# A fused attention and two-layer transformer on one Trainium2 core: where the norm's factor and offset go, when layer weights are split, and the order of loads and of the last FFN

## The chip, the cores and the metric

The kernel runs on one core of a Trainium2 chip. Its metric is the device time of one execution in microseconds (us). Five engines work side by side, each through its own instruction stream, and meet at semaphores: PE (matrix products), DVE (VectorE), ACT (ScalarE), POOL (GpSimd) and SP, which here only issues DMAs.

## The reference

`x` is 8 sequences of 512 tokens with 256 features, fp32. It is normalized to `xn`. One attention block gives `s` from `xn`, two transformer layers give `g`, and the output is `x + s * g`.

```python
xn = _layernorm(x)
s = attn(xn, w_q, w_k, w_v)        # 1 head of 256, rotary, causal, softmax over 512
for l in range(2):                  # the layers, on xn
    h = shift_token(x); q, k, v = split(h @ wqkv)          # 8 heads of 64
    q = l2norm(q) * qs; k = l2norm(k) * ksc; q, k = rotary_xpos(q, k)
    x = x + local_attention(q, k, v) @ wo                   # window of 128, look back one
    h = shift_token(x)
    h = (h - mean) / sqrt(var + 1e-5) * ln_g + ln_b
    h = h @ w1 + b1; a, gate = split(h)                     # 2 x 682 columns
    x = x + (a * gelu(gate)) @ w2 + b2
out = x0 + s * silu(x)
```

## The kernel before

All products are made in fp32 quality out of "fp32r" halves: an operand is split into a high part (a rounding copy by ACT) and a low part (operand minus high part, on DVE or POOL), and three products (high x high, high x low, low x high) are summed in PSUM. So every weight of a layer has to be loaded raw, split by ACT (`high_...`) and then by DVE (`low_...`) before PE can use it. The order of work on each engine is written out by hand, as a `step(i, ...)` per pass.

**The attention block** (lines 205 to 670) is a pipeline over the 8 sequences: pass `i` projects sequence `i` (front) and does softmax and values of sequence `i-1` (back); pass 0 has a front only, pass 8 a back only. Before it, wq, wk, wv are transposed by PE and split. SP issues, in this order (lines 289 to 302): x of sequence 0, ident, the three weights, the rotary tables and the mask, then all small tensors of the layers (38 DMAs, `load_small`), wo, w2 and wqkv of layer 0; then per pass the next x (line 307), once the current one is normalized, and the store of `s` (line 310). w1 shares its buffer with the tables and x, so it is loaded in the last pass. DVE waits for the mask (line 451) ahead of everything. In a pass DVE's `statistics(i+1)` stands before the rotations, and ACT's `norm(i+1)` before the copies of the later projections that free PE's banks. POOL multiplies the layers' rotary tables by the norm scales (line 324) before its first pass. In the last pass ACT and DVE split wqkv, w1, wo and w2. At the end all engines meet.

**The layers block** (lines 673 to 1434) has passes 0 to 16. Pass `i` runs the attention of item `i` (items 0 to 7 are layer 0, 8 to 15 layer 1) beside the feed-forward network (FFN) of item `i-1`. 15 passes (1 to 15) hold both, pass 0 attention only, pass 16, the last FFN, has its own order (lines 1139 to 1160 for DVE, 957 to 975 for ACT, 1355 to 1374 for PE) and interleaves the turning back of all outputs (`turned_back`: 4 transpositions, then ACT's silu, then DVE's `combine`, which multiplies by `s`, adds `x` and lets SP store). Pass 8 is the turn: it uses layer 1's attention weights and layer 0's FFN weights for the last time, so the weights of layer 1 are split in it.

In a pass PE projects four token tiles (`project(i, t)`, three banks each: q, k, v; four PSUM banks in a ring). It may write bank `3t+c` only when DVE has turned, or ACT copied, the one four before. DVE rotates q and k of a tile (lines 1038 and 1044, `turned`), sums squares (1048), and has the FFN's norm between: `less_mean` in rotate 0, `sum_squares` (1128) before rotate 1, `normalize` (1134) between rotate 1 and rotate 2. ACT's `high_f` (955) and POOL's `low_f` (827) split the result, PE's `hidden` (1260) uses it. POOL adds (805) and scales (812) the rotated tiles in between. After the norms of tile 3 ACT changes its table and does the gelus.

The norm's factor `ln_g` and offset `ln_b` are folded into w1 and b1: w1 is split as `w1 * g` (lines 154 and 163), and `b1 + w1' b` is made by 44 products of one column (`b1_products`, line 197) and one addition on DVE (line 202).

Of the kernel before, what the change touches and what calls it, by code (L numbers as in the profile page):

```python
# [14 lines left out]
P = 128  # L15
# [53 lines left out]
class Weights:  # L69
# [4 lines left out]
    def __init__(self, ctx, nc, io):  # L74
# [17 lines left out]
        self.b1raw = sb("b1raw", [P, LAYERS, W1T])  # L92
# [5 lines left out]
        names = ("wq_in0 wq_in1 w1_in small tabs w1pad w2pad wo_in wo_hi wo_lo w2_in w2_hi w2_lo b1pad wq_hi wq_lo w1_hi w1_lo b1_ps b1_sb").split()  # L98
# [23 lines left out]
    def load_small(self, sp, scl, scls):  # L122
# [3 lines left out]
        for l in range(LAYERS):  # L126
# [11 lines left out]
            for s in range(2):  # L138
                full = b1[s * HID:s * HID + HFULL * P].rearrange("(j p) -> p j", p=P)
                sp.dma_start(self.b1raw[:, l, s * HFULL:(s + 1) * HFULL], full, allow_slow_non_contiguous=True).then_inc(small, 16)  # L140
                rest = b1[s * HID + HFULL * P:(s + 1) * HID].rearrange("(p j) -> p j", j=1)
                sp.dma_start(self.b1raw[s * GATE0:s * GATE0 + HREM, l, 2 * HFULL:W1T], rest, allow_slow_non_contiguous=True).then_inc(small, 16)
# [4 lines left out]
    def high_wqkv(self, act, layer, stage, k):  # L147
        act.wait_ge(self.S[f"wq_in{k}"], 16 * (layer + 1))
        act.activation(self.wq_hi[:, k, :], stage[:, k, :], ACT.Copy).then_inc(self.S["wq_hi"], 1)

    def high_w1(self, act, layer, stage, k):
        act.wait_ge(self.S["w1_in"], 64 * (layer + 1))
        act.wait_ge(self.S["small"], self.SMALL)
# [3 lines left out]
    def low_wqkv(self, dve, layer, stage, k):  # L157
        dve.wait_ge(self.S["wq_hi"], KD * layer + k + 1)
        dve.tensor_tensor(self.wq_lo[:, k, :], stage[:, k, :], self.wq_hi[:, k, :].bitcast(F32), ALU.subtract).then_inc(self.S["wq_lo"], 1)
# [32 lines left out]
    def b1_products(self, pe, layer, stage, ps):  # L192
        pe.wait_ge(self.S["w1_in"], 64 * (layer + 1))
        pe.wait_ge(self.S["small"], self.SMALL)
        for j in range(W1T):
            for k in range(KD):
                last = pe.matmul(ps[:, j:j + 1], stage[:, k, j * P:(j + 1) * P], self.bcol[:, layer, k:k + 1], start=(k == 0), stop=(k == KD - 1))
        last.then_inc(self.S["b1_ps"], 1)

    def b1_columns(self, dve, layer, ps):  # L200
        dve.wait_ge(self.S["b1_ps"], layer + 1)
        dve.tensor_tensor(self.b1col[:, layer, :], ps[:, 0:W1T], self.b1raw[:, layer, :], ALU.add).then_inc(self.S["b1_sb"], 1)


def attention_block(nc, outer, io, W, xT, ident, identb, ones, epsc):
# [4 lines left out]
    with ctx:  # L210
# [18 lines left out]
        stage1 = tables[:, 0:KD * W1T * P].rearrange("p (k n) -> p k n", k=KD)  # L229
# [32 lines left out]
        names = ("id_in id_bf consts w_in c_in w_tr w_hi w_lo x_in0 bn agg lnv rstd xn xT_ps xT_hi xT_sb xT_lo "  # L262
# [10 lines left out]
        def pipeline(e, step):  # L273

            step(0, True, False)
            with e.Fori(1, B - 1) as i:
                step(i, True, True)
            step(B - 1, True, True)
# [9 lines left out]
        def _(sp):  # L288
            sp.dma_start(x_in[:, :, :], x_v[0]).then_inc(S["x_in0"], 16)
            for j, w in enumerate(("wq", "wk", "wv")):  # L290
                if j == 0:
                    sp.dma_start(ident[:, :], io["ident"]).then_inc(S["id_in"], 16)
                sp.dma_start(wraw[:, KD * j:KD * (j + 1), :], io[w].rearrange("(k p) d -> p k d", p=P)).then_inc(S["w_in"], 16)
# [3 lines left out]
            W.load_small(sp, scl, scls)  # L297
            W.load_wo(sp, 0)
            sp.wait_ge(WS["w2pad"], 1)
            W.load_w2(sp, 0)  # L300
            sp.wait_ge(S["w_tr"], 3)
            W.load_wqkv(sp, 0, stage_q)

            def step(i, front, back):
                if has_next(i, front):
                    ge(sp, S["xn"], i + 1)
                    sp.dma_start(at(x_in[:, :, :].unsqueeze(1), 0), x_v[bass.ds(i + 1, 1)].rearrange("b p t d -> p b t d")).then_inc(S["x_in0"], 16)
                if back:
                    ge(sp, S["o_sb"], TT * i)
                    sp.dma_start(s_v[bass.ds(i - 1, 1)].rearrange("b p t d -> p b t d"), O[:, :, :].unsqueeze(1)).then_inc(S["out_dma"], 16)  # L310
                if isinstance(i, int) and i == B - 1:
                    W.load_w1(sp, 0, stage1)
# [4 lines left out]
        def _(pool):  # L317
            pool.wait_ge(S["c_in"], 48)

            pool.wait_ge(WS["small"], W.SMALL)  # L320
            for l in range(LAYERS):
                for tab, s in ((W.cosT, scl), (W.sinT, scls)):
                    rows = tab[:, l].rearrange("p t j d -> p t (j d)")
                    pool.tensor_tensor(rows, rows, s[:, l].rearrange("p j d -> p (j d)").unsqueeze(1).broadcast_to([P, TT, 2 * DH]), ALU.mult).then_inc(WS["tabs"], 1)

            def step(i, front, back):
                if front:
                    for t in range(TT):
# [7 lines left out]
                        pool.tensor_tensor(dst[:, :, :, 1], src[:, :, :, 0], tab[:, :, :, 1], ALU.mult).then_inc(S["t2_done"], 1)  # L336
            pipeline(pool, step)

        @block.scalar
        def _(act):  # L340
# [42 lines left out]

            def step(i, front, back):
# [8 lines left out]
                if not front:  # L393
                    W.high_wqkv(act, 0, stage_q, 0)
# [8 lines left out]
                if not front:  # L403
# [1103 lines left out]
```

## Time and profile before

| what | value |
|---|---|
| runs | 1488.77 us median of 3 (1487.1 to 1489.69) |
| the profiled execution | 1489.53 us, its span 1487.7 us, TensorE clock 0.98 of full |
| busy | PE 1399.3 us (94%), DVE 961.0 (65%), ACT 850.7 (57%), POOL 752.6 (51%) |
| chain that ended last | PE 72%, ACT 6% |
| DMA | 33.28 MB, 22 GB/s over the span |
| splitting a weight on DVE | w1 1.6 us each of two, wo 1.2, wqkv 1.7 each of two |
| a rotary table product on POOL | 1.28 us, four of them |

Busy shares are averages over stages that differ. What a change is worth is read where it acts: in the waits of PE, and in the timeline around them. "PE waits" are times in which PE's queue was held by a semaphore; idle time of an engine that nobody waits for costs nothing.

### The profile page before, as it was taken

The numbers are of one execution on the slowest core, as the hardware profiler recorded it, in microseconds if no ns is written. First come the engines' busy times: TensorE is split into PE (matmuls) and PEld (weight loads), VectorE is DVE, ScalarE is ACT, GpSimd is POOL, SyncE is SP. The second block draws the span as 40 slices with busy tenths as digits, with TensorE's granted clock in tenths as the row PEclk, the third lists the DMA queues.
The fourth block names the chain that finished last, engine by engine and source line by source line (L and its number), as shares of the span: only waits on it lengthen the run. The fifth ranks groups of instructions, "written<-read, shape, count | busy, mean of one in ns | idle before, by whom it ended". The sixth has DMA issues, their size and how long they took to land.

```text
span 1487.7 us, 24262 instructions
## 1 busy us (share of the span) xinstructions
PE 1399.3 (94%) x7828; PEld 1065.6 (72%) x7828; DVE 961.0 (65%) x2664; ACT 850.7 (57%) x2174; POOL 752.6 (51%) x514
## 2 busy tenths in 40 slices
PE   3999997899999999999999999999999999999967
PEld 2777775677777777777676767777777777777746
DVE  2676666576767676767676767666666666666646
ACT  1555554565656565656556564747474747474743
POOL 2342325374747474747474644747474747474700
PEclk9899998999999999999999999999999999999989
DMA  6101120000000000000001010000000000000064
GB/s 196 43 28 56 43 66 1 1 1 1 0 0 0 0 0 0 0 0 0 0 1 44 15 58 1 1 0 0 0 0 0 0 0 0 0 0 0 0 195 143
DMA packets 35239, 33.28 MB, mean 22 GB/s; under 512 B 8364, under 2 KB 32896, under 8 KB 35200
## 3 DMA queue, kind: packets, MB, share of 16 engines
q1 hardware_dynamic: 35200, 32.79, 6.9%
q8 instruction: 21, 0.34, 0.1%
q14 instruction: 18, 0.15, 0.0%
HBM read 24.39 MB, written 8.39 MB: 22 GB/s over the span
## 4 chain that ended last, share of the span: by engine, by line
PE 72%; ACT 6%; issue 3%; DVE 1%; POOL 1%; DMA 1%; ACTq 0%; SPq 0%; DVEq 0%; POOLq 0%
PE l_psF L1260 9%; PE l_ring L1234 9%; PE l_psP L1234 8%; PE l_ring L1260 7%; PE l_ring L1329 7%; PE l_psP L1313 7%; PE l_psF L1347 6%; PE l_psS L1270 4%; PE l_psS L1282 4%; ACT l_att L936 4%; PE l_psF L1299 4%; PE l_ring L1270 2%; PE l_psS L1299 2%; PE l_psF L1245 1%; PE l_psF L1241 1%
## 5 line engine op out<-in xcount | busy, mean ns | idle before, releaser
L805 POOL TENSOR_TENSOR l_att<-l_att 128x1024 f32<-128x1024 f32 x64 | 154.2, 2409 | 320.8 <-DVE l_att L1044 320.8
L852 POOL TENSOR_TENSOR l_att<-l_att,l_rinv 128x1024 f32<-128x1024 f32 x64 | 121.1, 1893 | 67.2 <-DVE l_rinv L1101 67.2
L821 POOL TENSOR_TENSOR l_u_lo<-l_att,l_u_hi 128x512 fp32r<-128x512 f32 x90 | 115.4, 1291 | 58.5 <-ACT l_u_hi L911 58.5
L916 ACT ACTIVATE l_att<-l_psP 128x384 f32<-128x384 f32 (+1 forms) x128 | 70.1, 548 | 130.5 <-PE l_psP L1313 130.5
L1106 DVE COPY l_att<-l_psP 128x384 f32<-128x384 f32 (+1 forms) x128 | 78.9, 616 | 83.7 <-PE l_psP L1313 81.7
L1313 PE MATMUL l_psP<-ident,l_att 128*128 128x128 f32 x896 | 125.8, 281 | 2.2 <-DVE l_att L1106 1.5
L1313 PEld LDWEIGHTS l_psP<-ident,l_att 128*128 128x128 f32 x896 | 99.7, 143 | 32.3 <-issue 30.1
L812 POOL TENSOR_TENSOR l_att<-l_att,l_rn 128x1024 f32<-128x1024 f32 x64 | 121.5, 1911 | 0.0
L936 ACT ACTIVATE l_att<-l_psF,l_nb 128x256 f32<-128x256 f32 x256 | 117.6, 483 | 0.0
L1094 DVE CUSTOM_DVE_ANT_0 l_psF<-l_psF,w_mask 128x256 f32<-128x256 f32 x256 | 101.2, 458 | 25.2 <-issue 25.2
L1329 PE MATMUL l_ring<-l_att 128*64 128x256 f32 (+1 forms) x1024 | 111.5, 360 | 1.4 <-ACT l_att L916 1.4
L936 ACT ACTIVATE l_att<-l_psS,l_nb 128x128 f32<-128x128 f32 (+1 forms) x256 | 104.5, 431 | 3.2 <-DVE l_nb L1094 2.8
L1329 PEld LDWEIGHTS l_ring<-l_att 128*64 128x64 f32 x1024 | 68.2, 137 | 51.7 <-issue 17.6
L1058 DVE SCALAR_TENSOR_TENSOR l_att<-l_psF,w_b,l_att 128x512 f32<-128x512 f32 x45 | 33.8, 751 | 108.3 <-ACT l_att L903 108.3
L1094 DVE CUSTOM_DVE_ANT_0 l_psS<-l_psS,w_mask 128x128 f32<-128x128 f32 (+1 forms) x256 | 83.6, 389 | 19.7 <-issue 19.5
L869 ACT ACTIVATE l_att<-l_ring 128x512 f32<-128x512 f32 x64 | 38.1, 595 | 96.6 <-PE l_ring L1234 96.6
L1234 PE MATMUL l_psP<-w_wq_hi,l_hhi 128*128 128x512 f32 x192 | 87.8, 457 | 0.0
L1260 PE MATMUL l_psF<-l_fhi,w_w_hi 128*128 128x512 f32 x192 | 80.7, 420 | 7.0 <-DVE l_flo L1145 7.0
L1234 PE MATMUL l_ring<-w_wq_hi,l_hhi 128*128 128x512 f32 x192 | 76.9, 401 | 7.3 <-POOL l_hlo L816 6.3
L335 POOL TENSOR_TENSOR a_t<-a_raw,a_tables 128x256 f32<-128x256 f32 x32 | 29.0, 907 | 107.7 <-ACT a_raw L348 107.7
L1299 PE MATMUL l_psF<-l_att 64*128 64x256 f32 x512 | 72.5, 402 | 9.5 <-ACT l_att L936 9.5
L1048 DVE TENSOR_REDUCE l_ssq<-l_att 128x16 f32<-128x1024 f32 x64 | 77.7, 1214 | 0.0
(202 smaller groups left out, 4064.4 us busy)
## 6 DMA issues: line engine op xcount, KB each, us to landing
a_tables<-in_x SPq DMA_DIRECT2D x8, 512.0 KB, 4.1
scratch_s<-a_o SPq DMA_DIRECT2D x8, 512.0 KB, 3.0
l_att<-in_x SPq DMA_DIRECT2D x8, 512.0 KB, 7.6
l_att<-scratch_s SPq DMA_DIRECT2D x8, 512.0 KB, 8.9
out_dram<-l_att SPq DMA_DIRECT2D x7, 512.0 KB, 5.1
aw_stage<-in_wqkv SPq DMA_DIRECT2D x2, 768.0 KB, 7.1
l_att<-in_wqkv SPq DMA_DIRECT2D x2, 768.0 KB, 5.4
w_w_raw<-in_w SPq DMA_DIRECT2D x2, 640.0 KB
```

What stands on the lines that cost most here:

```text
L805: pool.tensor_tensor(rot[:, t, :], rot[:, t, :], t2[t % 2], ALU.add).then_inc(S["added"], 1)
L812: pool.tensor_tensor(r, r, along(rn[:, t, :], DH), ALU.mult).then_inc(S["rot_done"], 1)
L821: pool.tensor_tensor(U_lo[0:rows, j, :], gate_of(j, attn)[0:rows, :], U_hi[0:rows, j, :].bitcast(F32), ALU.subtract).then_inc(S["u_lo"], 1)
L852: pool.tensor_tensor(pr, pr, along(inv, 2 * P), ALU.mult).then_inc(S["p_done"], 1)
L936: last = act.activation(Pr[u % 3][:, g * 2 * P + c0:(g + 1) * 2 * P], ps[:, g * 2 * P + c0:(g + 1) * 2 * P], ACT.Exp, bias=nb[:, u % 3, g: ...
L1094: last = dve.tensor_tensor_reduce(out=block, in0=block, in1=maskT[:, c0:2 * P], scale=1.0, scalar=3e38, op0=ALU.add, op1=ALU.min, accum_ou ...
L1234: last = pe.matmul(proj_of[(3 * t + c) % 4], a[:, k, t * P:(t + 1) * P], w[:, k, c * INNER:(c + 1) * INNER], start=(m == 0), stop=(m == 3 ...
L1260: last = pe.matmul(hidden_of[j % 2][bank], w[:, k, tile * P:(tile + 1) * P], a[:, k, :], start=(m == 0), stop=(m == 3 * KD - 1))
L1270: last = pe.matmul(down_of[c], w[:, k, c * P:(c + 1) * P], u[:, k, :], start=(k == 0 and m == 0), stop=(k == HT - 1 and m == 2))
L1299: last = pe.matmul(ps[:, par * 512 + tt * 2 * P + c0:par * 512 + (tt + 1) * 2 * P], QT[rows, pair, t * P:(t + 1) * P], KT[rows, pair, max( ...
L1313: last = pe.transpose(psP[:, dst:dst + P], Pr[u % 3][:, src:src + P], ident[:, :])
L1329: last = pe.matmul(ring[pair % 2][rows, t * P:t * P + w], V[:, t, h * DH:(h + 1) * DH], PT[:, par, t * 2 * P:t * 2 * P + w], start=(t == 0 ...
```

## The change

- The norm's factor and offset are applied to the activations: DVE's `normalize` is, per half, a product with factor and inverse deviation together and then an addition of the offset, with a semaphore `scaled` between. w1 is split as it is; `b1_products` and `b1_columns` are gone and b1 is loaded straight into its columns.
- w1 of layer 0 gets a buffer of its own. SP issues the second x first, then all weights and small tensors of layer 0 (w1 and w2 last), all in pass 0. The wait for tables and mask on DVE moves behind the split of wq, wk, wv; PE waits for each of these weights by itself.
- Layer 0's wqkv is split in pass 6 of the attention block (now by q, k and v columns), w1 and wo in pass 7, w2 in pass 8. POOL scales the tables in pass 8.
- In the turn, wo of layer 1 is split between the units of the softmax instead of before them; DVE makes w1's low parts after the units, and w2's after `h_ready`. PE waits for wqkv by thirds.
- In the last FFN, DVE sums the squares before `combine(1)`, PE turns back outputs 9 to 13 before `hidden`, ACT their silus before the gelus, `combine(5)` moves into the loop over hidden tiles.

```diff
-    def high_wqkv(self, act, layer, stage, k):
+    def high_wqkv(self, act, layer, stage, c):
+        for k in range(KD):
+            act.wait_ge(self.S[f"wq_in{k}"], 16 * (layer + 1))
+        cols = slice(c * INNER, (c + 1) * INNER)
+        act.activation(self.wq_hi[:, :, cols], stage[:, :, cols], ACT.Copy).then_inc(self.S["wq_hi"], 1)
...
-        act.activation(self.w1_hi[:, k, :], stage[:, k, :], ACT.Copy, scale=self.gcol[:, layer, k:k + 1]).then_inc(self.S["w1_hi"], 1)
+        act.activation(self.w1_hi[:, k, :], stage[:, k, :], ACT.Copy).then_inc(self.S["w1_hi"], 1)
...
-        dve.scalar_tensor_tensor(out=self.w1_lo[:, k, :], in0=stage[:, k, :], scalar=self.gcol[:, layer, k:k + 1],
-                                 in1=self.w1_hi[:, k, :].bitcast(F32), op0=ALU.mult, op1=ALU.subtract).then_inc(self.S["w1_lo"], 1)
-
+        dve.tensor_tensor(self.w1_lo[:, k, :], stage[:, k, :], self.w1_hi[:, k, :].bitcast(F32), ALU.subtract).then_inc(self.S["w1_lo"], 1)
...
+            def layer_weights():
+                W.load_small(sp, scl, scls)
+                W.load_wo(sp, 0)
+                sp.wait_ge(S["w_tr"], 3)
+                W.load_wqkv(sp, 0, stage_q)
+                W.load_w1(sp, 0, stage1)
+                sp.wait_ge(WS["w2pad"], 1)
+                W.load_w2(sp, 0)
 
             def step(i, front, back):
                 if has_next(i, front):
                     ge(sp, S["xn"], i + 1)
                     sp.dma_start(at(x_in[:, :, :].unsqueeze(1), 0), x_v[bass.ds(i + 1, 1)].rearrange("b p t d -> p b t d")).then_inc(S["x_in0"], 16)
+                if not back:
+                    layer_weights()
...
+            def prepare(i, part):
+
+                if isinstance(i, int) and i == B - 2:
+                    W.high_wqkv(act, 0, stage_q, part)
+                if isinstance(i, int) and i == B - 1:
+                    if part < KD:
+                        W.high_w1(act, 0, stage1, part)
+                    else:
+                        W.high_wo(act, 0)
+                if isinstance(i, int) and i == B and part == 2:
+                    W.high_w2(act, 0)
...
-            dve.wait_ge(S["c_in"], 48)
...
+                if front:
+                    rotate(i, 2)
+                    rotate(i, 3)
+                if isinstance(i, int) and i == B - 2:
+                    for c in range(3):
+                        W.low_wqkv(dve, 0, stage_q, c)
+                if isinstance(i, int) and i == B - 1:
                     for k in range(KD):
                         W.low_w1(dve, 0, stage1, k)
                     W.low_wo(dve, 0)
+                if not front:
                     W.low_w2(dve, 0)
...
+                    act.preload_act_table_set(SILU)
                     high_f()
+                    for n in range(10, 14):
+                        silu(n)
...
+                        if turn and u == 4:
+                            W.high_wo(act, 1)
...
                     for k in range(KD):
-                        last = dve.tensor_tensor(dF[:, k], dF[:, k], psF[:, 0:N], ALU.mult)
+                        dve.scalar_tensor_tensor(out=dF[:, k], in0=dF[:, k], scalar=W.gcol[:, lf, k:k + 1], in1=psF[:, 0:N],
+                                                 op0=ALU.mult, op1=ALU.mult).then_inc(S["scaled"], 1)
+                    for k in range(KD):
+                        ge(dve, S["scaled"], KD * (i - 1) + k + 1)
+                        last = dve.tensor_scalar(dF[:, k], dF[:, k], W.bcol[:, lf, k:k + 1], None, ALU.add)
                     last.then_inc(S["hn_done"], 1)
...
                     less_mean()
                     combine(0)
+                    sum_squares()
                     combine(1)
-                    sum_squares()
                     normalize()
...
-                        if turn and UNITS <= u < UNITS + KD:
-                            W.low_w1(dve, 1, stage1, u - UNITS)
+                        if turn and u == 5:
+                            W.low_wo(dve, 1)
...
                 if turn:
-                    W.low_w2(dve, 1)
+                    for k in range(KD):
+                        W.low_w1(dve, 1, stage1, k)
...
+                if turn:
+                    W.low_w2(dve, 1)
             pipeline(dve, step)
...
-                    for n in range(4, 9):
+                    for n in range(4, 10):
                         turned_back(n)
                     variance(i)
-                    turned_back(9)
+                    for n in range(10, 14):
+                        turned_back(n)
                     for j in range(HT):
                         hidden(i, j, attn)
```

## Rows read from the trace of the kernel before

**Rows 1.** Waits of PE over the whole span: total us, times, longest us.
```profile
PE l_psS L1299 <- ACT l_att L936: 9.9, 16, 2.4
...
PE a_ring L593 <- ACT a_raw L348: 8.8, 1, 8.8
...
PE l_psF L1260 <- DVE l_flo L1145: 7.0, 1, 7.0
PE l_psF L1245 <- DVE l_ffn L1128: 6.9, 1, 6.9
```
**Rows 2.** Timeline of the start, and the landing of the first x (line 289).
```profile
DMA to landing us min/median/max: 3.7/3.7/3.7
...
10.92 1.41 DVE L456 BATCH_NORM_STATS2 a_stats<-a_tables 128x6 f32<-128x256 f32 x4 [9.55 <-DMA a_mask<-in_amask]
...
24.68 15.96 SPq L307 DMA_DIRECT2D a_tables<-in_x  x2
...
33.50 1.41 DVE L456 BATCH_NORM_STATS2 a_stats<-a_tables 128x6 f32<-128x256 f32 x4 [12.12 <-DMA a_tables<-in_x]
...
54.10 1.39 DVE L456 BATCH_NORM_STATS2 a_stats<-a_tables 128x6 f32<-128x256 f32 x4
```
**Rows 3.** Timeline of the attention block's end.
```profile
217.71 0.39 SPq L310 DMA_DIRECT2D scratch_s<-a_o  x1
...
225.07 0.16 DVE L202 TENSOR_TENSOR w_b<-a_psT,w_b1raw 128x11 f32<-128x11 f32 x1
```
**Rows 4.** The turn: timeline, and two stretches (us, busy PE, PEld, DVE, ACT, POOL; PEclk, DMA).
```profile
887.97 5.58 PE L197 MATMUL l_psS<-w_b,l_ffn 128*128 128x1 f32 x44
...
902.25 1.82 DVE L189 TENSOR_TENSOR w_w_lo<-w_w_raw,w_w_hi 128x1280 fp32r<-128x1280 f32 x2 [0.77 <-ACT w_w_hi L183]
...
904.40 0.49 PE L1234 MATMUL l_ring<-w_wq_hi,l_hhi 128*128 128x512 f32 x1
...
906.46 0.69 DVE L1218 TENSOR_SCALAR l_ffn<-xT 128x1024 f32<-128x1024 f32 x1
...
892.00:894.00 2.00, 2.00 (x12) 2.00 (x12) 0.00 (x0) 0.00 (x0) 0.00 (x0) 0.53 0.03 10
...
866.00:868.00 2.00, 2.00 (x11) 1.35 (x8) 0.89 (x6) 0.68 (x4) 1.50 (x1) 0.50 0.03 8
```
**Rows 5.** Timeline of the last FFN and the end.
```profile
1438.45 1.22 DVE L1083 TENSOR_TENSOR xT<-xT,l_att 128x1024 f32<-128x1024 f32 x1 [2.81 <-DMA l_att<-scratch_s]
...
1451.50 0.80 PE L1260 MATMUL l_psF<-l_fhi,w_w_hi 128*128 128x512 f32 x1 [6.98 <-DVE l_flo L1145]
...
1472.93 0.60 PE L1339 MATMUL l_psP<-ident,xT 128*128 128x128 f32 x4
...
1485.04 0.37 SPq L795 DMA_DIRECT2D out_dram<-l_att  x1
```
**Rows 6.** Timeline of a middle pass around the normalization; the other 14 repeat it.
```profile
605.27 1.28 DVE L1134 TENSOR_TENSOR l_ffn<-l_ffn,l_psF 128x512 f32<-128x512 f32 x2
...
606.45 1.90 POOL L812 TENSOR_TENSOR l_att<-l_att,l_rn 128x1024 f32<-128x1024 f32 x1
606.46 0.69 DVE L1038 TENSOR_TENSOR l_att<-l_psP,w_cos 128x512 f32<-128x512 f32 x1
...
608.48 0.40 PE L1234 MATMUL l_psP<-w_wq_hi,l_hhi 128*128 128x512 f32 x1
...
617.57 0.68 DVE L1114 COPY l_att<-l_psS 128x512 f32<-128x512 f32 x1
...
617.92 1.11 PE L1282 MATMUL l_psS<-ident,l_att 128*128 128x128 f32 x8
```
**Rows 7.** Timeline: the same `tensor_scalar` beside POOL and alone (one of POOL's four).
```profile
36.46 0.87 POOL L335 TENSOR_TENSOR a_t<-a_raw,a_tables 128x256 f32<-128x256 f32 x1 [5.69 <-ACT a_raw L348]
36.55 3.52 DVE L468 TENSOR_SCALAR a_xn<-a_tables,a_mv,a_rstd 128x256 f32<-128x256 f32 x4
...
57.98 1.37 DVE L468 TENSOR_SCALAR a_xn<-a_tables,a_mv,a_rstd 128x256 f32<-128x256 f32 x4
```

More of the change, by code:

```diff
@@ L190, in low_w2 @@
         last.then_inc(self.S["w2_lo"], 1)
[L192 to L202, printed above, removed]
 def attention_block(nc, outer, io, W, xT, ident, identb, ones, epsc):
@@ L318, in _, with layer_tables @@
             pool.wait_ge(S["c_in"], 48)
[L320 to L324, printed above, removed]
+            def layer_tables():
+                pool.wait_ge(WS["small"], W.SMALL)
+                for l in range(LAYERS):
+                    for tab, s in ((W.cosT, scl), (W.sinT, scls)):
+                        rows = tab[:, l].rearrange("p t j d -> p t (j d)")
+                        pool.tensor_tensor(rows, rows, s[:, l].rearrange("p j d -> p (j d)").unsqueeze(1).broadcast_to([P, TT, 2 * DH]), ALU.mult).then_inc(WS["tabs"], 1)
             def step(i, front, back):
@@ L418, in step @@
                     out(i, 3)
-                if not front:
-                    for k in range(KD):
-                        W.high_w1(act, 0, stage1, k)
-                    W.high_wo(act, 0)
-                    W.high_w2(act, 0)
                 if front:
@@ L972, in step @@
                     act.preload_act_table_set(SILU)
-                    for n in range(10, 2 * B):
+                    for n in range(14, 2 * B):
                         silu(n)
@@ L998, in step @@
                         high((i + 1) % B, i + 2)
-                    if turn and j == TT:
-                        W.high_wo(act, 1)
                 if attn:
@@ L1014, in step @@
                         if last and u == UNITS + 3:
-                            for k in range(KD):
-                                W.high_wqkv(act, 1, stage, k)
+                            for c in range(3):
+                                W.high_wqkv(act, 1, stage, c)
                     if turn:
@@ L1202, in step @@
                 if last:
+                    for c in range(3):
+                        W.low_wqkv(dve, 1, stage, c)
+                if turn:
                     for k in range(KD):
-                        W.low_wqkv(dve, 1, stage, k)
-                if turn:
-                    W.low_w2(dve, 1)
+                        W.low_w1(dve, 1, stage1, k)
                 if attn:
@@ L1367, in step @@
                     down(i, 0, range(HT))
[L1368 to L1370 removed]
+                    down(i, 1, range(0, 3))
                     turned_back(14)
[L1372 removed]
+                    down(i, 1, range(3, HT))
                     turned_back(15)
                     return
[L1375 to L1376 removed]
                 if attn:
[L1378 removed]
+                    project(i, 0, la if turn or not ffn else None)
                 if attn and ffn:
@@ L1418, in step @@
                             down(i, 1, range(5, HT))
-                        if turn and u == UNITS + 1:
-                            W.b1_products(pe, 1, stage1, psS[:, N:2 * N])
                     if turn:
```

84 lines of the change are left out of this document (28 added, 56 removed).

## The prediction

> **What bounds the kernel now.** I read the waits of PE first, because the page's chain gives PE 72% of the span. PE is busy nearly without a gap, and its long waits are few [rows 1]: 8.8 us in the start, two of 7 us in the last feed-forward (FFN), and in the softmax stretches short ones, 2.4 us at the longest. So there are two questions: what each hole gives back, and whether the change opens a new one in the 15 passes that run an attention and an FFN side by side. The timeline of the start shows why PE stands there [rows 2]: DVE starts its first statistics at 10.92, because it waits for the mask (line 451), although x is issued at 0.75 and lands 3.7 us later; and the second x is issued at 24.68, behind all small loads, wo, w2 and wqkv, so that DVE stands 12.12 us until 33.50 and ACT, waiting for the same statistics, cannot free PE's banks.
>
> **Start.** *First x.* Statistics can begin at 4.5 instead of 10.92, 6.4 us sooner. PE also needs the split weights; their transposes end about 9 by the loads' order, so of the 6.4 some 6.2 arrive. *Second x.* It is issued as soon as the first is normalized, near 8.5, and lands long before it is wanted; PE's 8.8 us go [rows 1]. Together -15. *What is late next.* The layer weights are issued behind the second x: about 22 us of issues (4.81 to 24.7 now, plus four for w1), 9 to 31. The third x waits for SP and lies behind wo, wqkv, w1 and w2, 4.2 MB. Now 3.3 MB land between 22.3 and 33.5 [rows 2], so 4.7 MB land about 41.5. The third statistics, at 54.10 now [rows 2], are wanted at 54.1 - 15 = 39. That gives back 3. **Start: -12**, between -16 (no third stall) and -8 (it costs twice as much).
>
> **End of the attention block.** Now DVE ends with the b1 columns at 225.2, while the last store is issued at 217.71 and lands 3 us later [rows 3]; both engines then meet at the block's end. With the weights split in passes 6 and 7 the store would be last: 4.3 us gained. But DVE gets three subtractions (1.6, 1.6, 1.2 us) behind pass 7's rotations, where it has 3.3 us free, and POOL starts its four table products (1.28 each) at the same moment. Both read two tensors from SBUF; if they take turns, the last pass begins 4 us late. **-0.5**, between -4 and +1.
>
> **Turn** (pass 8). The 44 one-column products take PE from 887.97 to 893.5, and the clock goes to half for the next 6.6 us [rows 4]: PE work of 3.5 us is stretched by 3. Both go: -8.4. Yet the wait for w2's low part stays at the pass's end (line 1428), and DVE now makes it behind `h_ready`. Today it is ready when PE ends the output at 904.3. After the change DVE must first add the output, sum and copy, to 907.1, then split w2 in 1.8 us [rows 4]: PE stands from 904.3 to 909, 4.7 us, and like the holes of 7 us it leaves with a slow clock, +1.5. Queued behind that wait is the whole next pass. Wo's split leaves the place before the first scores, where the 2.4 us wait and the slow clock behind it lie, and goes between the units, where ACT and DVE feed PE closely: an estimate of -2, bounded by that wait on one side and by its 1.2 us plus a POOL instruction of 1.9 on the other. **-4**, between -8 and +2.
>
> **Last FFN.** The sum of squares comes before `combine(1)`, which stood 2.8 us for its load [rows 5]; the 6.9 us wait falls to some 2. Next late: `combine(1)`, still held by its load to 1438.45 and ahead of the normalization until 1440.9. From there factor and offset (2.2 us instead of 1.3), high part (1.1) and low part (1.2) lead to 1445.5, and two transpositions whose silu is behind the high part to 1445.9, instead of 1451.50: -5.6. At the very end the way from 1472.93, where the first output half is done, to the last store at 1485.04 is 12.1 [rows 5]. Four transpositions leave it, and line 1155 no longer holds DVE; what is left is 18 products 0.23 apart, one transposition of 0.5, and the chain of add, transposition, silu, product and sum, 3.7: 8.4, so -3.7. **-9**, between -11 and -6.
>
> **Normalization, 15 passes.** This decides. Two products become two products with the factor (each no shorter) and two additions of a column, 128x512 in SBUF. Alone such an addition costs between 0.34 (the 128x256 `tensor_scalar` of line 468, 1.37 for four) and 0.6. But those same four took 3.52 us at 36.55, where POOL ran four instructions of 0.9 one after the other [rows 7]: each waited for one POOL instruction to end. In every pass POOL starts its scaling of `rot` (1.90 us) at 606.45, and DVE is done with today's two products at 606.46 [rows 6]. So the first addition comes 0.1 us after POOL's start and stands until 608.35; both are through at 609.0. The Trainium skill has a rule for it (SBUF — State Buffer, Who interferes with whom): GpSimd and a DVE instruction in a two-port mode, as `tensor_scalar` can be, take one shared port pair for the whole instruction, and "the other fully blocks". By that rule the trace agrees. By another of its pages (VectorE: DVE Perf Modes, the perf-mode tier table) fp32 `tensor_scalar` in SBUF runs at twice the rate, which alone would make the additions cheap: the sum with it alone would be the first rival's.
>
> Behind the additions on DVE is the rotation of the third token tile: from 606.46 to 609.0, 2.5 us late. PE may fill the next bank only when that tile's q is turned, now at 607.8, 0.7 before PE wants it at 608.48 [rows 6]. So PE stands 1.9 us. POOL's low part of the FFN input comes 1.4 late, inside that. Then comes the second gate: DVE's chain of norms, 2.5 late, holds ACT's table load and first gelu, and so the copy of K at 617.57, which ends 0.1 before PE's second transposes want it at 617.92 plus 0.5. This takes PE from 1.9 to 2.4. DVE waits for PE again at the pass's end, so each pass pays once: **15 x 2.4 = +36**. Bounds: 0.4 a pass, +6 (no blocking and the short price: rotations 0.9 late, of which 0.7 are slack at the first gate and 0.1 to 0.5 at the second), and 4.1, +62 (each stop also costs the clock).
>
> Sum: -12 - 0.5 - 4 - 9 + 36 = +10.5. The profiled execution took 1489.53 us (1.83 around its span of 1487.7), so 1500.0; it stands 0.76 over the median of 1488.77, so against the median **1499**.
>
> **Rivals.**
> *The additions slip past POOL* (faster). The margin is only 0.1 us. If DVE starts first, or an instruction with one pointer and one operation doesn't collide, the additions take 0.9 to 1.3 a pass on DVE, of which PE sees 0.4 to 1. -25.5 + 6 to 15 gives 1469 to 1478, middle 1473. For: the four at 36.55 had two pointers and 256 elements. Against: POOL had started 0.09 us before the first of them and won each time [rows 7]. 0.32. The Trainium skill's same section says that issue order decides who blocks, which is this rival's rule as well as the forecast's.
> *The clock follows* (slower still). After the 2.4 us wait the clock was half in 866 to 868 [rows 4]; a 1.9 us stop may do it too. If that costs 1.7 (half of the 3.3 us in which products take twice as long) in a third to all of the passes: 1499 + 8 to 25, 1507 to 1524. Against: PE is otherwise dense there. 0.14.
> *The third x is in time and the two engines don't fight at the block's end*, with blocking: -3 and -4, 1492, the edge of no change. 0.16.
> *The change doesn't do what it says at the turn*: if w2's split stayed cheap (its loads come early, and DVE slips it in before PE ends), 5 us less; if the added waits cost double, 5 more. That lies in the forecast's own width. The forecast: 0.38.
>
> The range holds 8 in 10: 1470 to 1512, leaving out the better half of the first rival's low end and the worst of the clock. The likeliest case's own range is 1493 to 1505. A measurement of this kernel can tell about 0.2%, 3 us, from no change. Faster by more: the first rival and 0.02 of the third, 0.34. Within: 0.10 of the third. Slower: the forecast, the clock and 0.04 of the third, 0.56.
>
> **What would show it.** In a middle pass: additions of which the first lasts near 2 us, starting in POOL's scaling; PE waiting once for `turned` near 1.9 us, 15 times, with "DVE l_att" as releaser, and passes 2.4 us longer. Start: PE's first transposes of x at 10.6, no 8.8 us wait, a DVE wait of 1 to 4 us for the third x. Turn: no line 197, a PE wait of 4 to 5 us before the next pass, released by the low part of w2. End: sum of squares at 1436 in today's time. The forecast is wrong if the additions take 0.4 to 0.5 us each beside POOL, or if passes keep their length; then the gains of start and end stand alone.

## The result, and the profile after

The changed kernel takes 1508.82 us (median of 4 runs, 1508.24 to 1509.92) against 1488.72 of the kernel before: a ratio of 1.0137, 95% interval 1.0119 to 1.0155. It is 20 us slower. Forecast were 1499 and a range of 1470 to 1512. The profiled execution took 1508.82 us, its span is 1507.0.

One DVE instruction divides the difference well: the copy that makes the next FFN's input ready (`h_ready`, line 1218 before, 1217 after) runs once in each of the 16 passes with an attention. These are the two answers for that line, first of before, then of after. The three numbers behind `x16` are its shortest, median and longest time in ns, and the two behind them its starts in passes 0 and 15:

```profile
L1218 DVE TENSOR_SCALAR l_ffn<-xT x16: 685/689/690, 295.9 to 1430.2; 128x1024 f32 x13, 128x1024 f32<-128x1024 f32 x3
```

```profile
L1217 DVE TENSOR_SCALAR l_ffn<-xT x16: 685/687/689, 284.2 to 1458.3; 128x1024 f32 x13, 128x1024 f32<-128x1024 f32 x3
```

The stretch up to the first copy is 11.7 us shorter, the one from the last copy to the end of the span 8.8 (57.5 before, 48.7 after). The 15 passes between them are 39.8 us longer (1174.1 against 1134.3). -11.7 + 39.8 - 8.8 gives the 19.3 us by which the spans differ. The passes, then, took what start and end gave, and 19 us more.

PE's waits over the whole span, as in [rows 1], say what the passes wait for (in all, times, the longest):

```profile
PE l_psP L1237 <- DVE l_att L1041: 28.4, 15, 2.2
...
PE l_ring L1237 <- POOL l_hlo L810: 8.6, 1, 8.6
...
PE l_psP L1342 <- ACT xT L915: 6.0, 4, 5.0
PE l_ring L1237 <- DVE w_w_lo L188: 4.7, 1, 4.7
PE a_psS L607 <- ACT a_p L364: 4.7, 1, 4.7
...
PE l_psS L1285 <- DVE l_att L1111: 1.9, 7, 0.3
```

The first row is new and stands once in each pass with an attention and an FFN: 1.9 us for DVE's `turned`. The last row is the forecast's second gate, DVE's copy of K: 0.3 us in 7 passes. The hole of [rows 1] in the start (8.8) is gone. The last FFN had two of 7.0 and 6.9; it now has one of 5.0, in which PE waits for ACT's silus (`xT`), and one of 1.9. Two new single ones are as long as each other: the turn (`w_w_lo`) and the last attention step (`a_p`). The 8.6 us for `l_hlo` stand between the two blocks; before, PE made the b1 products there and then waited 6.3.

**A middle pass**, the one after the copy at 516.87, answers to [rows 6]. DVE, POOL and PE from the timeline:

```profile
527.00 1.40 DVE L1131 SCALAR_TENSOR_TENSOR l_ffn<-l_ffn,w_g,l_psF 128x512 f32<-128x512 f32 x2
528.32 2.46 DVE L1135 TENSOR_SCALAR l_ffn<-l_ffn,w_b 128x512 f32<-128x512 f32 x2
...
528.17 1.92 POOL L806 TENSOR_TENSOR l_att<-l_att,l_rn 128x1024 f32<-128x1024 f32 x1
...
530.70 0.68 DVE L1035 TENSOR_TENSOR l_att<-l_psP,w_cos 128x512 f32<-128x512 f32 x1
...
532.09 0.50 PE L1237 MATMUL l_psP<-w_wq_hi,l_hhi 128*128 128x512 f32 x1 [1.90 <-DVE l_att L1041]
```

POOL's scaling starts at 528.17, the first addition 0.15 later; POOL is done at 530.09, and the two additions together take 2.46 us. From the first product to the first rotation it is 3.70 us, where before it was 1.19 [rows 6]: the rotations are 2.5 late and PE stands 1.90. The line's own answer shows that the addition is not always so long:

```profile
L1135 DVE TENSOR_SCALAR l_ffn<-l_ffn,w_b x32: 472/478/2069, 295.7 to 1470.0; 128x512 f32<-128x512 f32 x32
```

Alone an addition takes 0.47 us; the first of each pair takes up to 2.07. The passes come in two lengths, as three copies in a row show (starts of line 1217):

```profile
361.51 0.69 DVE L1217 TENSOR_SCALAR l_ffn<-xT 128x1024 f32 x1
...
438.80 0.69 DVE L1217 TENSOR_SCALAR l_ffn<-xT 128x1024 f32 x1
...
516.87 0.69 DVE L1217 TENSOR_SCALAR l_ffn<-xT 128x1024 f32 x1
```

77.29 us and 78.07. In the longer ones the granted clock falls right behind PE's wait. Two stretches of 3 us, of such a pass and of a shorter one (busy PE, PEld, DVE, ACT, POOL; PEclk, DMA):

```profile
533.00:536.00 3.00, 3.00 (x9) 2.34 (x8) 2.96 (x7) 0.95 (x3) 3.00 (x2) 0.50 0.00 0
301.00:304.00 3.00, 3.00 (x15) 2.44 (x14) 2.96 (x7) 1.45 (x4) 3.00 (x2) 1.00 0.00 0
```

At 0.50 of its clock PE starts 9 products where it starts 15 at 1.00. The copies put this at 0.8 us a pass, in 8 passes of the 15.

**The attention block's end.** Four starts of PE measure start and last step: its first transposition in the second attention step, the same in the last step, the last values, and the first product of the layers. First of before, then of after:

```profile
65.46 0.60 PE L602 MATMUL a_psT<-ident,a_rot 128*128 128x128 f32 x4
...
200.21 0.60 PE L602 MATMUL a_psT<-ident,a_rot 128*128 128x128 f32 x4
...
215.21 1.96 PE L628 MATMUL a_psO<-a_v,a_pt 128*128 128x256 f32 x8 [0.66 <-ACT a_o L378]
...
230.26 0.76 PE L1234 MATMUL l_ring<-w_wq_hi,l_hhi 128*128 128x512 f32 x1 [6.33 <-POOL l_hlo L816]
```

```profile
51.41 0.60 PE L598 MATMUL a_psT<-ident,a_rot 128*128 128x128 f32 x4
...
186.01 0.60 PE L598 MATMUL a_psT<-ident,a_rot 128*128 128x128 f32 x4
...
207.90 1.97 PE L624 MATMUL a_psO<-a_v,a_pt 128*128 128x256 f32 x8 [0.66 <-ACT a_o L372]
...
218.49 0.77 PE L1237 MATMUL l_ring<-w_wq_hi,l_hhi 128*128 128x512 f32 x1 [8.62 <-POOL l_hlo L810]
```

DVE, POOL and PE in the last step (answers to [rows 3]):

```profile
188.84 5.30 DVE L164 TENSOR_TENSOR w_w_lo<-aw_stage,w_w_hi 128x1408 fp32r<-128x1408 f32 x2
194.07 2.28 DVE L172 TENSOR_TENSOR w_wo_lo<-w_wo_raw,w_wo_hi 128x1024 fp32r<-128x1024 f32 x1
...
190.02 2.64 POOL L316 TENSOR_TENSOR w_cos<-w_cos,a_scl 128x512 f32<-128x512 f32 x1
...
197.18 2.90 PE L607 MATMUL a_psS<-a_qk 128*128 128x384 f32 x4 [4.67 <-ACT a_p L364]
```

Both engines are slowed: DVE's w1 subtraction takes 2.65 us where it took 1.6, POOL's table product 2.64 where it took 1.28. PE waits 4.67 us for what stands behind them on DVE. The clock of the 6 us around that wait (columns as above) is at 0.53:

```profile
196.00:202.00 6.00, 4.82 (x11) 2.88 (x12) 2.26 (x9) 1.66 (x7) 0.00 (x0) 0.53 0.00 0
```

**The turn**, DVE and PE (answers to [rows 4]), and in a fence of its own the 7 us behind it (columns as above):

```profile
901.46 3.15 DVE L164 TENSOR_TENSOR w_w_lo<-l_ffn,w_w_hi 128x1408 fp32r<-128x1408 f32 x2
...
906.54 0.69 DVE L1217 TENSOR_SCALAR l_ffn<-xT 128x1024 f32<-128x1024 f32 x1
907.14 1.81 DVE L188 TENSOR_TENSOR w_w_lo<-w_w_raw,w_w_hi 128x1280 fp32r<-128x1280 f32 x2
...
909.29 0.79 PE L1237 MATMUL l_ring<-w_wq_hi,l_hhi 128*128 128x512 f32 x1 [4.72 <-DVE w_w_lo L188]
```

```profile
909.00:916.00 7.00, 6.71 (x18) 5.28 (x19) 1.91 (x4) 1.20 (x2) 0.00 (x0) 0.57 0.00 0
```

**The start and the last FFN** (answers to [rows 2, 5]): the first and third statistics, the issues of the second and third x, then the sum of squares, PE's wait for the silus, the first hidden product and the last store.

```profile
4.17 1.41 DVE L456 BATCH_NORM_STATS2 a_stats<-a_tables 128x6 f32<-128x256 f32 x4 [2.53 <-DMA a_tables<-in_x]
...
8.07 0.38 SPq L298 DMA_DIRECT2D a_tables<-in_x  x1
...
32.62 0.39 SPq L298 DMA_DIRECT2D a_tables<-in_x  x1
...
40.15 1.41 DVE L456 BATCH_NORM_STATS2 a_stats<-a_tables 128x6 f32<-128x256 f32 x4 [0.86 <-DMA a_tables<-in_x]
...
1464.45 0.69 DVE L1125 TENSOR_TENSOR l_ffn<-l_ffn 128x512 f32<-128x512 f32 x1 [0.82 <-ACT l_ffn L939]
...
1472.23 1.09 PE L1342 MATMUL l_psP<-ident,xT 128*128 128x128 f32 x4 [5.03 <-ACT xT L915]
...
1473.83 0.78 PE L1263 MATMUL l_psF<-l_fhi,w_w_hi 128*128 128x512 f32 x1
...
1504.34 0.37 SPq L789 DMA_DIRECT2D out_dram<-l_att  x1
```

The third x landed when it was wanted, but for 0.9 us. From the copy at 1458.33 the first hidden product is 15.5 us away, where it was 21.3.

### The profile page after: what moved, and what is told of

Its sections match the earlier page's. It is cut to its first block, busy times and chain, and to the rows that moved or that the text cites. A ratio compares the mean times of both kernels' runs of the same rounds, so it can differ in the third digit from the quotient of the medians.

```text
span 1507.0 us, 24047 instructions
## 1 busy us (share of the span) xinstructions
PE 1399.7 (93%) x7740; PEld 1061.7 (70%) x7740; DVE 1001.6 (66%) x2696; ACT 852.3 (57%) x2177; POOL 757.0 (50%) x514
## 4 chain that ended last, share of the span: by engine, by line
PE 52%; DVE 16%; issue 8%; ACT 7%; POOL 1%; DMA 1%; DVEq 0%; ACTq 0%; SPq 0%; POOLq 0%
PE l_psF L1263 8%; PE l_ring L1332 7%; PE l_psP L1316 6%; PE l_ring L1263 6%; PE l_psF L1350 5%; PE l_psS L1273 4%; DVE l_att L1035 4%; DVE l_att L1041 4%; PE l_psF L1302 3%; ACT l_att L930 3%; DVE l_ssq L1045 3%; PE l_psS L1285 3%; PE l_psP L1237 3%; PE l_ring L1273 2%; PE l_psS L1302 2%
## 5 line engine op out<-in xcount | busy, mean ns | idle before, releaser
L1237 PE MATMUL l_psP<-w_wq_hi,l_hhi 128*128 128x512 f32 x192 | 93.9, 489 | 28.4 <-DVE l_att L1041 28.4
L1237 PE MATMUL l_psP<-w_wq_hi,l_hlo 128*128 128x512 f32 x192 | 80.3, 418 | 0.0
L1237 PE MATMUL l_psP<-w_wq_lo,l_hhi 128*128 128x512 f32 x192 | 80.0, 417 | 0.0
```

Of the source, the lines that this page charges most:

```text
L1237: last = pe.matmul(proj_of[(3 * t + c) % 4], a[:, k, t * P:(t + 1) * P], w[:, k, c * INNER:(c + 1) * INNER], start=(m == 0), stop=(m == 3 ...
```

## The experiments

### The normalization alone, and all but it

Is the length of the passes the normalization's, and does it need anything else of the change? `n_alone` puts the new `normalize` into the kernel before:

```diff
-                        last = dve.tensor_tensor(dF[:, k], dF[:, k], psF[:, 0:N], ALU.mult)
+                        dve.scalar_tensor_tensor(out=dF[:, k], in0=dF[:, k], scalar=W.gcol[:, lf, k:k + 1], in1=psF[:, 0:N], ...)
...
+                        last = dve.tensor_scalar(dF[:, k], dF[:, k], W.bcol[:, lf, k:k + 1], None, ALU.add)
```

> The kernel before with only the new normalization: the product takes the factor, and the two additions of the column follow. Factor and offset stay folded into the weights too, so they are applied twice and the output is another; the work per pass is otherwise that of before. Theory (in each of the 15 passes that run attention beside an FFN the additions stand behind POOL's scaling, 2.5 us; in some of them TensorE's clock then falls to half, 0.8 us more): 15 x 2.5 = 38 plus 0 to 12, so 1527 to 1538 us. Rival A (the length of the passes in the changed kernel comes from other edits, such as the order of the splits, and the normalization costs only its own 1 us a pass): 1500 to 1505. Rival B (the half clock belongs to the changed kernel's other parts): exactly 1527, no pass longer than 77.3.

1525.35 us, ratio 1.0243 (1.0226 to 1.026): 36.5 us for the normalization. The copies are 77.27 us apart in the middle passes, 2.5 more than before. The clock stays full in them: all 15 waits are 1.56 to 1.72 us long. The time is 2 below the theory's 1527, as the turn's pass grew by only 0.9 us (87.37 from copy to copy, 86.49 before). Rival A falls, and what rival B says of the clock holds: without the other edits it doesn't fall. They make the wait longer: ahead of it PE's products follow each other every 0.233 us in the kernel before and in `n_alone`, every 0.229 in the changed kernel and in `no_n`, so PE is there 0.2 us sooner and stands 1.9 instead of 1.7. Which edit does that was not tested.

`no_n` is the changed kernel with the two plain products of before, the same lines the other way round.

> The changed kernel with the normalization of before: two products with the deviation alone. The factor and the offset of the norm are left out altogether. Theory: the passes fall back to 74.8 us, the half clock in 8 of them goes with the waits, and the other edits stand alone: 1508.8 - 38 - 6 = 1464 to 1467 us. Rival (parts of the lengthening come from elsewhere): above 1475.

1464.10 us, ratio 0.9835 (0.9819 to 0.9851). The passes are 74.8 us long. The whole rest of the change gives 24.7 us, and the normalization takes 44.7 in the changed kernel.

### What makes an addition long

`add_psum` lets the additions read from PSUM:

```diff
+                    z = (psF[:, N:2 * N], psF[:, 0:N])
...
-                        dve.scalar_tensor_tensor(out=dF[:, k], in0=dF[:, k], ...)
+                        dve.scalar_tensor_tensor(out=z[k], in0=dF[:, k], ...)
...
-                        last = dve.tensor_scalar(dF[:, k], dF[:, k], W.bcol[:, lf, k:k + 1], None, ALU.add)
+                        last = dve.tensor_scalar(dF[:, k], z[k], W.bcol[:, lf, k:k + 1], None, ALU.add)
```

> The changed kernel, the two products written to PSUM and the two additions reading from there. Same results, same count of instructions. Theory (an addition of one column from SBUF to SBUF has to wait for POOL, one from PSUM has not): each addition takes 0.6 us, the pair 1.2 instead of 2.4, PE's wait falls from 1.9 to about 0.7, passes are 1.1 shorter, and the clock stays full: 1508.8 - 16.5 - 6 = 1486, 1484 to 1493. Rival (the additions' 1.2 us each is what such an instruction costs, whatever POOL does, or PSUM makes no difference to it): 1508 unchanged.

1486.29 us, ratio 0.9983 (0.9974 to 0.9993). The addition's line:

```profile
L1136 DVE TENSOR_SCALAR l_ffn<-l_psF,w_b x32: 739/743/747, 295.4 to 1446.0; 128x512 f32<-128x512 f32 x32
```

All 32 take 0.74 us, though POOL's scaling runs beside them: from PSUM an addition is dearer alone (0.47 from SBUF) and never stopped. Passes are 76.2 us, PE's wait is 0.8, and the clock stays full.

`add_tt` spreads the column along the row and adds tensor to tensor:

```diff
-                        last = dve.tensor_scalar(dF[:, k], dF[:, k], W.bcol[:, lf, k:k + 1], None, ALU.add)
+                        last = dve.tensor_tensor(dF[:, k], dF[:, k], W.bcol[:, lf, k:k + 1].broadcast_to([P, N]), ALU.add)
```

> The changed kernel, each addition written as a tensor-tensor addition of the column spread along the row, both operands in SBUF. Same results. Theory A (only the one-tensor form collides with POOL's scaling as a whole instruction; two-tensor instructions of both engines share the path and each gets slower): additions of 0.6 to 1.1 us, POOL's scaling stretched from 1.9 to about 3, passes between 75.8 and 77.3 us, 1486 to 1508. Theory B (any instruction of DVE on SBUF waits for POOL to end): additions as now, 1508 to 1509. Theory C (a tensor-tensor form doesn't meet POOL at all): 1484 to 1493, POOL's scaling stays at 1.9.

1521.31 us, ratio 1.0214 (1.0194 to 1.0235), slower than all three theories had it.

The line's answer, and the timeline of a middle pass:

```profile
L1135 DVE TENSOR_TENSOR l_ffn<-l_ffn,w_b x32: 677/682/2334, 296.3 to 1482.3; 128x512 f32<-128x512 f32 x32
```

```profile
531.94 2.93 DVE L1135 TENSOR_TENSOR l_ffn<-l_ffn,w_b 128x512 f32<-128x512 f32 x2
...
531.80 1.92 POOL L806 TENSOR_TENSOR l_att<-l_att,l_rn 128x1024 f32<-128x1024 f32 x1
```

The first addition waits here too, and POOL's scaling keeps its 1.92 us, so nothing is shared: theories A and C fall. Theory B has the mechanism right for this addition and the time wrong. Behind the stop the second addition costs its own 0.6 instead of 0.4 us, PE waits 2.4 us, passes are 78.5, and the clock falls in 13 of the 15. Theory B's "any instruction of DVE on SBUF" is too wide: the products just ahead of the additions, SBUF with PSUM, are not stopped in any of these kernels (1.40 us for the two), though POOL is at work beside them. The Trainium skill (SBUF — State Buffer, Who interferes with whom) says that a DVE instruction with two SBUF inputs contends with a GpSimd instruction that reads SBUF. The trace agrees: 2.33 us for the stopped addition, 0.68 for the median one. My prediction had drawn only on what it says of the two-port modes.

`pool_second` leaves the additions as they are and puts POOL behind them:

```diff
                     add(i, 1)
+                    if ffn:
+                        ge(pool, S["hn_done"], i)
                     scale(i, 0)
```

> The changed kernel with one wait more: POOL begins its scaling of the first token tile only when DVE's two additions are done. Same results, and the additions stay as they are, SBUF to SBUF. Theory (the additions are long only because POOL's instruction has begun before them): each takes 0.47 us, the pair 0.9 instead of 2.4, DVE's rotations are 1.0 late instead of 2.5, POOL's scaling and its low part come 1.3 later than in the changed kernel at first, which PE sees as some tenths; passes of 75.7 to 76.5 us, clock full: 1508.8 - 15 x (1.6 to 2.3) - 0 to 6 = 1474 to 1484 us. Rival (POOL's own lateness moves to PE: the low part of the FFN's input or the third tile's addition is what PE waits for): 1490 to 1505, PE waiting over 1 us a pass with POOL as the releaser.

1479.16 us, ratio 0.9932 (0.9915 to 0.9948): 29.7 us back for one wait. The line's answer, then DVE and POOL in a middle pass:

```profile
L1137 DVE TENSOR_SCALAR l_ffn<-l_ffn,w_b x32: 476/479/485, 298.2 to 1442.4; 128x512 f32<-128x512 f32 x32
```

```profile
525.26 0.87 DVE L1137 TENSOR_SCALAR l_ffn<-l_ffn,w_b 128x512 f32<-128x512 f32 x2
...
526.21 1.90 POOL L806 TENSOR_TENSOR l_att<-l_att,l_rn 128x1024 f32<-128x1024 f32 x1 [1.03 <-DVE l_ffn L1137]
```

No addition is long now. POOL stands 1.0 us before its scaling, and PE has no wait for it in the middle passes. They are 75.7 us, 0.9 more than before, and PE's wait for `turned` is down to 0.3 us:

```profile
PE l_psP L1239 <- DVE l_att L1043: 4.5, 13, 0.6
```

With `add_psum` this shows that the additions are long because a POOL instruction has begun before them.

`act_add` takes them off DVE:

```diff
+                def offset():
+                    for k in range(KD):
+                        ge(act, S["scaled"], KD * (i - 1) + k + 1)
+                        last = act.activation(dF[:, k], dF[:, k], ACT.Identity, bias=W.bcol[:, lf, k:k + 1])
+                    last.then_inc(S["hn_done"], 1)
...
-                    evacuate(i, 2)
+                    evacuate(i, 2, offset if ffn else None)
```

> The changed kernel with the two additions taken off DVE: ScalarE adds the column in place (two activations of 128x512 with a bias, between its second square of the third token tile and its copy of V), then makes the high part as now. Same results. In the trace of the kernel before, ScalarE stands 0.8 us at exactly that place. Theory (the passes are long because DVE's rotations stand behind the additions; off DVE only the product's 0.1 us and some 0.4 us of a later low part are left): passes of 74.9 to 75.3 us, full clock: 1464 + 2 to 8 = 1466 to 1472 us. Rival (ScalarE is itself close to the path there, each of its 1.2 us is paid in full): 1464 + 18 = 1482.

1466.27 us, ratio 0.9857 (0.9841 to 0.9874), the theory. Passes are 74.9 us; ACT's additions fill a hole, and PE waits 0.37 us for POOL's low part in each pass. Timeline of ACT, then the row of PE's waits:

```profile
595.22 1.33 ACT L952 ACTIVATE l_ffn<-l_ffn,w_b 128x512 f32<-128x512 f32 x2
```

```profile
PE l_psF L1268 <- POOL l_flo L821: 5.5, 15, 0.5
```

### The start

`start_alone` is the kernel before with the new order of loads and waits of the start, and POOL's tables after the first step:

```diff
+            def layer_weights():
...
                     sp.dma_start(at(x_in[:, :, :].unsqueeze(1), 0), x_v[bass.ds(i + 1, 1)]...)
+                if not back:
+                    layer_weights()
...
-            dve.wait_ge(S["c_in"], 48)
...
+            dve.wait_ge(S["c_in"], 48)
             pipeline(dve, step)
```

> The kernel before with only the start of the change: DVE no longer waits for the mask ahead of the first statistics, PE waits for its three weights one by one, the second x is issued ahead of the layer weights, and POOL's four table products come after the first step's rotations. The late w1 load, the splits at the end and all else are as before. Theory (the start gave 14 us and the end of the attention block took 2.4 back): 1488.8 - 14 = 1474 to 1476 us, and the start of the layers at 216.2 in place of 230.3. Rival (the start's gain needs the early splits too, or is partly eaten by a later wait for loads): 1478 to 1482.

1474.12 us, ratio 0.9907 (0.989 to 0.9923): 14.2 us, the theory; PE's first product of the layers starts at 216.35. `mask_kept` puts DVE's wait back ahead of the statistics in it, the last two lines of the diff undone.

> The version with only the new start (1474.1 us), and DVE's wait for the mask back ahead of its first statistics. Theory (the two halves of the start add: 6.2 us from the first statistics, 8 from the second x): 1474.1 + 6 = 1480, 1479 to 1482. Rival (the second x alone brings it, PE being held by its weights anyway): 1474 to 1476.

1480.57 us, ratio 0.994 (0.9925 to 0.9955). The mask's wait is worth 6.5 us. In the traces PE's first transposition of the second attention step stands at 51.57 in `start_alone`, 57.95 in `mask_kept` and 65.46 in the kernel before: 6.4 us for the mask's wait and 7.5 for the rest of the start. That rest is the second x together with PE's waits for its weights one by one and POOL's later tables; they were not parted.

### The end of the attention block

`tables_early` has POOL's table products of the changed kernel behind the first step's rotations:

```diff
-                else:
+                if not back:
                     layer_tables()
```

> The changed kernel with POOL's four products of the norm tables moved from the last attention step to behind the first step's rotations. Theory (in the last step they take turns with DVE's two w1 subtractions, 2.65 us each instead of 1.6, and with the one of wo, 2.3 instead of 1.2; PE then waits 4.7 us): DVE's three end 3.1 us sooner, PE's wait falls to 1.6 and the whole to 1505 to 1506 us. Rival (PE's wait comes from the place of the splits ahead of the last step's row maxima, not from POOL): 1508 to 1509, the subtractions short, the wait as long.

1501.89 us, ratio 1.0087 (1.007 to 1.0104): 6.9 us, more than the theory's 3.

```profile
189.03 3.15 DVE L164 TENSOR_TENSOR w_w_lo<-aw_stage,w_w_hi 128x1408 fp32r<-128x1408 f32 x2
192.10 1.22 DVE L172 TENSOR_TENSOR w_wo_lo<-w_wo_raw,w_wo_hi 128x1024 fp32r<-128x1024 f32 x1
...
194.16 1.53 PE L607 MATMUL a_psS<-a_qk 128*128 128x384 f32 x4 [0.78 <-ACT a_p L364]
...
202.95 1.97 PE L624 MATMUL a_psO<-a_v,a_pt 128*128 128x256 f32 x8 [0.66 <-ACT a_o L372]
```

The three subtractions take 4.3 us instead of 7.5, and PE's wait falls from 4.67 to 0.78. The same four products behind that wait take 1.53 us here and 2.90 in the changed kernel, where the clock stands at 0.53 from 196 to 202. The theory had the wait (1.6, measured 0.78) and not the clock. In the profiled execution the last step is 6.1 us shorter, of which 1.2 are lost in the start, where the tables now meet other work; that leaves 4.9, the difference of the spans. The median of the runs is lower still, but they lie far apart (two near 1499.8, two near 1504; the profiled one 1503.96), and what parts them was not traced: 4.9 is what the trace bears out.

### The turn

`turn_first` makes w1's low parts between the last units again, and w2's ahead of the output's addition:

```diff
-                    for k in range(KD):
-                        W.low_w1(dve, 1, stage1, k)
+                    W.low_w2(dve, 1)
                 if attn:
                     ge(dve, S["wo_ps"], i + 1)
...
-                if turn:
-                    W.low_w2(dve, 1)
```

> The changed kernel with DVE's order at the turn altered: w1's low parts back between the last units, w2's low part ahead of the addition of the output instead of behind the copy. Theory (PE stands 4.7 us at the turn for w2's low part, and the clock falls to half for the 7 us behind it, some 3 us more): w2's low part is ready near 904 when PE ends, the wait goes, the clock stays, 1508.8 - 5 to 8 = 1501 to 1504 us. Rival (the delay moves on: the addition of the output comes 1.8 us later and PE waits for the mean of the next pass instead): 1506 to 1508.

1502.61 us, ratio 1.0098 (1.0081 to 1.0115): 6.2 us back, the theory. PE no longer waits for w2's low part, and the granted clock of 910 to 913 is 1.00.

### The last FFN, and all together

`last_old` is `act_add` with the last FFN in the order of before: on DVE `combine(1)` ahead of `sum_squares()` and `combine(5)` behind the loop, on PE and ACT outputs 10 to 13 behind `hidden` again.

> The changed kernel with the additions on ScalarE (1466.3 us), and the last FFN in the order of before. Theory (the new order of the norm chain and of the last transpositions gives 9 us: 5.6 ahead of the first hidden tile, 3.5 at the very end): 1466.3 + 9 = 1475, 1473 to 1478. Rival (part of the 8.8 us between the traces came with the other edits): 1469 to 1472.

1476.05 us, ratio 0.9914 (0.9899 to 0.993): 9.8 us, the theory. PE stands 7.9 us for the first low part again.

`combined` has `act_add`, `tables_early` and `turn_first` together, and wo's low part in the last attention step:

```diff
-                    W.low_wo(dve, 0)
                 if not front:
+                    W.low_wo(dve, 0)
                     W.low_w2(dve, 0)
```

> The changed kernel with the four edits together: additions on ScalarE, table products behind the first step's rotations, wo's low part of the first layer in the last attention step (behind it PE only needs it in the layers), w1's and w2's low parts at the turn ahead of the output's addition. Theory (the costs found are separate places and add up): 1466.3 - 5 (last attention step) - 0.8 (wo) - 5.6 (turn) = 1455, 1452 to 1458 us. Rival (one of the gains was only the shift of the half clock in the passes, which is gone with the additions): 1460 to 1464.

1453.89 us (1453.61 to 1454.82), ratio 0.9763 (0.975 to 0.9776): the costs add up as the theory had it. It is 55 us faster than the changed kernel and 36 faster than the one before.

## Why the prediction was right, and where it was off

The steps, each against what the copies and PE's starts show, in us:

| step | forecast | measured |
|---|---|---|
| start | -12 | -14.1 |
| attention block's end | -0.5 | +2.3 |
| turn | -4 | -4.1 |
| last FFN | -9 | -8.8 |
| normalization, 15 passes | +36 | +37.8, and +6 for the clock |
| sum | +10.5 | +19.1 |

How the right column comes about: PE's first transposition of the second attention step starts at 51.41 instead of 65.46 (start). Its first product of the layers starts 11.8 sooner, 218.49 instead of 230.26, so 2.3 of the 14.1 are lost between. The normalization is 15 times the 2.52 us by which the shorter passes grew, the clock 8 times 0.8. The two passes around the turn (from the copy at 828.99 to that at 991.49) take 162.5 us instead of 161.6; less twice 2.52 that is -4.1. The spans differ by 19.3.

1508.82 lies in the stated range of 1470 to 1512, but above the likeliest case's own 1493 to 1505: what came is that case together with the rival that had the clock fall (1507 to 1524, chance 0.14). Some luck was in it too: the start gave 2.1 us more than forecast, the attention block's end 2.8 less, and the two nearly cancel.

**Normalization**: right in each link. The first addition starts 0.15 us after POOL's scaling (forecast 0.1) and lasts until POOL is done; PE stands 1.9 us (forecast 1.9); the second gate adds 0.27 (forecast 0.5) in the 7 passes in which the clock holds, and these are 2.5 us longer (forecast 2.4). `pool_second` and `add_psum` show the cause, `no_n` and `n_alone` the size. Rival 1, that the additions slip past POOL, did not happen.

**The clock** is the step that failed most: "Against: PE is otherwise dense there", with a chance of 0.14 and nothing in the sum. It fell in 8 passes, each for 0.8 us, where that rival had 1.7; half the passes, within its third to all, at half the price. A mean over the cases would have held some of it. Why 8 and not all is not settled: of 12 waits of 1.9 us 8 stand ahead of a half clock and 4 ahead of a full one, as does the longest wait, of 2.19.

**Start**: PE's first transpositions of x come 6.4 us sooner (10.40 instead of 16.82; forecast 6.2), those of the second x 14.9 (32.66 instead of 47.56; forecast 15). The term "that gives back 3" for the third x was too large. Its own figures, 41.5 and 39, differ by 2.5; the load landed at about 40.1, and DVE waited 0.9 us. PE paid that in full: from 32.66 to 51.41 it takes 18.75 us, before 17.90.

**Attention block's end**: the collision was named, but its price of 4 was too low. The meeting at the block's end gave 4.5 as forecast (4.3). From its first transposition to its last values the last step takes 21.9 us instead of 15.0, 6.9 longer instead of 4: PE's wait is 4.7, and it too was followed by a clock of 0.53, which that term had not counted. +2.3 lies outside its bound of +1.

**Turn**: the wait was forecast at 4.7 us with w2's low part as its cause and is 4.72. `turn_first` shows that this wait and the slow clock behind it cost 6; the forecast's two terms for them made 6.2. That 2 us come from wo's new place was not tested by itself.

**Last FFN**: the first hidden product came 5.8 us sooner (forecast 5.6), held at the last by two transpositions whose silus stand behind the high part, as forecast. The stretch behind it is 3.0 shorter (3.7). The sum of squares is 6.1 us behind the copy, which is 1436.3 in the time of before (forecast 1436).

## What to carry to other kernels

Before work is moved onto DVE with all its operands in SBUF, look up in the timeline what POOL does at that moment: if they meet, decide which goes first, read from PSUM, or give the work to ACT. Here one added wait on POOL was worth 30 us, and the additions on ACT 43. Where a change opens a new wait of PE of some 2 us in each pass, some slow clock behind it belongs into the sum.

## What was not expected of the hardware

- In the middle passes the engines don't share: POOL's scaling keeps its 1.92 us, and DVE's first addition, of 0.47, takes up to 2.07, until POOL is done. In the last attention step both are slow, 2.65 us for a DVE subtraction of 1.6 and 2.64 for a POOL product of 1.28. That fits engines that take turns, instruction by instruction; that they do is worked out from these lengths, not shown.
- An addition of a column is 0.47 us from SBUF and 0.74 from PSUM (128x512), and the dearer form gave the faster kernel by 22 us.
- How often the clock fell behind a wait of PE in these passes: in none of 15 at 0.8 us (`add_psum`), in none at 1.6 to 1.7 (`n_alone`), in 8 at mostly 1.9 (the changed kernel), in 13 at mostly 2.4 (`add_tt`).
